# A fused linear-attention and feed-forward layer on eight cores, with the order of its steps on four engines placed anew

### Which function is being tuned?

```python
def step(S, inp):
    q_t, k_t, v_t, g_t, b_t = inp
    S = S * jnp.exp(g_t)[..., None]
    err = v_t - jnp.einsum('bhk,bhkv->bhv', k_t, S)
    S = S + b_t[..., None, None] * (k_t[..., None] * err[..., None, :])
    o_t = jnp.einsum('bhk,bhkv->bhv', q_t, S)
    return (S, o_t)
...
q = _short_conv(hidden_states @ q_w, q_conv_w).reshape(B, T, H, Dk)
k = _short_conv(hidden_states @ k_w, k_conv_w).reshape(B, T, H, Dk)
v = _short_conv(hidden_states @ v_w, v_conv_w).reshape(B, T, H, Dv)
g = (hidden_states @ f_w1 @ f_w2).reshape(B, T, H, Dk)
gk = -jnp.exp(A_log)[:, None] * jax.nn.softplus(g + dt_bias.reshape(H, Dk))
beta = jax.nn.sigmoid(hidden_states @ b_w)
q = _l2norm(q) * Dk ** (-0.5)
k = _l2norm(k)
o = _kda_scan(q, k, v, gk, beta)
gate = (hidden_states @ g_w1 @ g_w2 + g_b2).reshape(B, T, H, Dv)
o = o * jax.lax.rsqrt(jnp.mean(o * o, axis=-1, keepdims=True) + EPS_NORM) * o_norm_w
o = o * jax.nn.sigmoid(gate)
attn = o.reshape(B, T, H * Dv) @ o_w
...
x = fwht(x * SU_ug) / SCALE
x = jax.nn.silu(x @ W_gate.T * (Wscale_ug[INTER:] * SCALE)) * (x @ W_up.T * (Wscale_ug[:INTER] * SCALE))
x = fwht(x * SU_dp) / SCALE
ffn = x @ W_down.T * (Wscale_dp * SCALE)
```

### What does the change do?

The steps and their instructions stay; the order in which GpSimd, TensorE, ScalarE and VectorE issue them is another. The loops run over more values of `i` (TensorE 37 instead of 24), so that more steps have a place of their own, and pairs 0, 1, 6 and 7 have places apart from those of pairs 2 to 5. Two helpers are new.

```diff
+    def later_pair(step, g, *which):
+
+        if 0 < g < GROUPS:
+            step(g, *which)
+
+    def earlier_pair(step, g, *which):
+
+        if 0 <= g < LAST:
+            step(g, *which)
```

TensorE, pairs 2 to 5, the end of an iteration before and its counterpart after (the last four lines of the calls now open the next value of `i`):

```diff
-                of_pairs(2, 5, project_q, i - 1)
...
-                of_pairs(1, 5, x_product, i - 2, 3)
...
-                of_pairs(1, 5, scan_state, i - 3, 3)
...
-                of_pairs(2, 5, project_v, i - 1, 0, 0)
...
-                of_pairs(1, 5, scan_u, i - 3, 3)
...
-                of_pairs(0, 5, turn_v, i - 2, 1)
-                of_pairs(2, 5, r_product, i - 2, 3)
...
-                of_pairs(1, 5, project_v, i - 1, 0, 1)
...
-                of_pairs(2, 5, scan_out, i - 3, 3)
-                of_pairs(1, 5, x_product, i - 2, 4)
...
+                of_pairs(2, 5, turn_v, i - 10, 1)
...
+                of_pairs(2, 5, project_v, i - 9, 0, 1)
...
+                of_pairs(2, 5, scan_out, i - 11, 3)
+                of_pairs(2, 5, x_product, i - 10, 4)
...
+                of_pairs(2, 5, project_q, i - 8)
+                of_pairs(2, 5, x_product, i - 9, 3)
...
+                of_pairs(2, 5, scan_state, i - 10, 3)
...
+                of_pairs(2, 5, project_v, i - 8, 0, 0)
...
+                of_pairs(2, 5, scan_u, i - 10, 3)
...
+                of_pairs(2, 5, r_product, i - 9, 3)
```

More of the change, by code:

```diff
@@ new lines, in _ @@
+                of_pairs(2, 5, key_root, i - 8)
+                if i == 9:
+                    join(1, 4)
+                if i == 15:
+                    scale_first(LAST, 4)
+                if i == 7:
+                    scale_first(0, 2)
+                if i == 14:
+                    scale_second(6, 4)
+                if i == 9:
+                    scale_first(1, 4)
+                if i == 8:
+                    scale_second(0, 4)
+                if i == 14:
+                    own_decay(LAST)
@@ new lines, in _ @@
+                if i == 16:
+                    scale_second(LAST, 7)
+                of_pairs(2, 6, join, i - 8, 5)
+                if i == 8:
+                    join(0, 5)
+                if i == 15:
+                    join(LAST, 5)
+                if i == 14:
+                    join(LAST, 1)
+                if i == 9:
+                    scale_second(1, 4)
+                    join(1, 5)
+                if i == 15:
+                    join(LAST, 6)
+                if i == 10:
+                    output_root(0)
@@ new lines, in _ @@
+                of_pairs(2, 5, scale_first, i - 8, 5)
+                if i == 1:
+                    join(0, 1)
+                if i == 15:
+                    scale_first(LAST, 5)
+                if i == 11:
+                    output_root(1)
+                if i == 4:
+                    scale_first(0, 1)
+                if i == 13:
+                    own_decay(6)
+                if i == 9:
+                    key_root(1)
+                if i == 14:
+                    join(6, 6)
@@ new lines, in _ @@
+            for i in range(37):
+                if i == 11:
+                    scan_u(0, 3)
+                if i == 10:
+                    x_product(0, 4)
+                if i == 17:
+                    scan_out(6, 3)
+                of_pairs(2, 5, turn_v, i - 10, 1)
+                if i == 16:
+                    r_product(6, 3)
+                of_pairs(2, 5, project_v, i - 9, 0, 1)
+                if i == 18:
+                    scan_state(LAST, 3)
+                if i == 10:
+                    sums_of_squares(1)
+                if i == 17:
+                    x_product(LAST, 5)
+                of_pairs(2, 5, scan_out, i - 11, 3)
+                of_pairs(2, 5, x_product, i - 10, 4)
+                if i == 12:
+                    out_product(0)
+                if i == 10:
+                    r_product(0, 4)
+                if i == 15:
+                    project_g(LAST, 0)
+                if i == 16:
+                    ffn_rotate()
+                if i == 11:
+                    x_product(1, 4)
+                    half_scores(1)
+                if i == 16:
+                    half_scores(6)
+                    x_product(6, 4)
+                if i == 11:
+                    scan_out(0, 3)
+                of_pairs(2, 5, half_scores, i - 10)
+                if i == 17:
+                    half_scores(LAST)
+                if i == 9:
+                    project_v(0, 0, 1)
+                if i == 11:
+                    r_product(1, 4)
+                if i == 10:
+                    project_gate(0)
+                of_pairs(2, 5, r_product, i - 10, 4)
+                if i == 12:
+                    scan_out(1, 3)
+                if i == 1:
+                    project_k(0, 0, 1)
+                if i == 13:
+                    out_product(1)
+                if i == 16:
+                    r_product(6, 4)
+                of_pairs(2, 5, sums_of_squares, i - 9)
+                if i == 15:
+                    sums_of_squares(6)
+                if i == 10:
+                    x_product(0, 5)
+                    turn_keys(0, 0)
+                if i == 11:
+                    x_product(1, 5)
+                if i == 10:
+                    r_product(0, 5)
+                of_pairs(2, 5, x_product, i - 10, 5)
+                of_pairs(2, 5, project_g, i - 8, 0)
+                if i == 17:
+                    r_product(LAST, 5)
+                of_pairs(1, 5, r_product, i - 10, 5)
+                if i == 7:
+                    project_g(1, 0)
+                of_pairs(2, 5, pair_scores, i - 9)
+                if i == 15:
+                    pair_scores(6)
+                of_pairs(2, 5, out_product, i - 12)
+                of_pairs(2, 5, project_gate, i - 10)
+                if i == 9:
+                    pair_scores(0)
+                if i == 11:
+                    project_gate(1)
+                of_pairs(1, 5, turn_half, i - 10)
+                if i == 17:
+                    turn_half(LAST)
+                if i == 16:
+                    sums_of_squares(LAST)
+                    pair_scores(LAST)
+                if i == 5:
+                    low_rank_b()
+                if i == 18:
+                    scan_u(LAST, 3)
+                if i == 10:
+                    turn_half(0)
+                if i == 16:
+                    x_product(6, 5)
+                if i == 9:
+                    sums_of_squares(0)
+                if i == 14:
+                    project_g(6, 0)
+                if i == 17:
+                    output_sums(6)
+                if i == 15:
+                    project_g(LAST, 1)
+                of_pairs(1, 5, project_g, i - 8, 1)
+                of_pairs(2, 5, scores, i - 9, 1)
+                if i == 9:
+                    scores(0, 1)
+                    project_v(0, 1, 0)
+                of_pairs(2, 5, x_half, i - 10)
+                if i == 17:
+                    x_half(LAST)
+                if i == 1:
+                    project_g(0, 1)
+                of_pairs(2, 5, output_sums, i - 11)
+                if i == 12:
+                    output_sums(1)
+                if i == 10:
+                    pair_scores(1)
+                if i == 16:
+                    project_gate(6)
+                if i == 10:
+                    scores(1, 1)
+                if i == 17:
+                    ffn_gate_up(1)
+                if i == 16:
+                    r_product(6, 5)
+                if i == 15:
+                    project_v(6, 1, 0)
+                if i == 17:
+                    r_half(LAST)
+                if i == 10:
+                    x_half(0)
+                if i == 18:
+                    scan_out(LAST, 3)
+                if i == 10:
+                    project_v(1, 1, 0)
+                if i == 4:
+                    project_q(0)
+                if i == 18:
+                    output_sums(LAST)
+                    ffn_turn_back(0)
+                if i == 15:
+                    project_v(6, 1, 1)
+                if i == 10:
+                    turn_keys(0, 1)
+                if i == 14:
+                    project_g(6, 1)
+                    project_k(6, 0, 0)
+                if i == 11:
+                    x_half(1)
+                if i == 9:
+                    project_v(0, 1, 1)
+                if i == 0:
+                    low_rank_g()
+                if i == 15:
+                    scores(6, 1)
+                if i == 17:
+                    turn_keys(LAST, 0)
+                of_pairs(2, 6, turn_keys, i - 10, 0)
+                if i == 16:
+                    ffn_gate_up(0)
+                if i == 11:
+                    turn_keys(1, 0)
+                if i == 15:
+                    project_k(LAST, 0, 0)
+                if i == 9:
+                    project_k(1, 0, 0)
+                if i == 11:
+                    output_sums(0)
+                    turn_keys(1, 1)
+                if i == 15:
+                    project_k(LAST, 0, 1)
```

(330 more changed lines are left out.)

1962 lines of the change are left out of this document (738 added, 1224 removed).

### Where does the old version spend its time?

One profiled execution on the slowest core, in us unless ns is written; L12 is line 12 of the kernel. 1 busy time (PEld: TensorE's weight loads), 2 busy tenths in 40 slices (PEclk: granted clock), 3 DMA queues, 4 the chain that ended last, 5 costly groups with the idle time before them and its releaser, 6 DMA issues.

```text
span 379.1 us, 19616 instructions; the slowest of 8 cores (370.2 to 379.1 us)
## 1 busy us (share of the span) xinstructions
PE 328.6 (87%) x8520; PEld 235.0 (62%) x8520; DVE 235.9 (62%) x584; ACT 201.9 (53%) x425; POOL 224.0 (59%) x227
## 2 busy tenths in 40 slices
PE   0694798899999899978999989989999999799875
PEld 0351357566756685657766766576567767678864
DVE  3446747867693879447885986578638862442281
ACT  1289335695466644914586558547685444214521
POOL 2316369868666975476667766777478865632000
PEclk9998578999999998989999999999899958957999
DMA  7962000040004000400031003000020000000000
GB/s 182 326 226 70 3 3 7 3 144 3 3 4 145 6 3 2 144 2 5 4 100 48 4 5 123 23 5 5 2 73 3 7 2 3 5 4 2 2 1 16
DMA packets 5413, 16.33 MB, mean 43 GB/s; under 512 B 848, under 2 KB 1744, under 8 KB 4944
## 3 DMA queue, kind: packets, MB, share of 16 engines
q1 hardware_dynamic: 4464, 14.48, 12.1%
q10 hardware_dynamic: 864, 0.60, 0.6%
HBM read 14.94 MB, written 0.13 MB: 40 GB/s over the span
## 4 chain that ended last, share of the span: by engine, by line
PE 71%; DVE 11%; issue 8%; ACT 8%; DMA 1%; POOL 0%; ACTq 0%; DVEq 0%; POOLq 0%
PE ps L712 8%; PE ps L702 7%; PE ps L842 5%; PE ps L827 5%; PE ps L901 5%; PE ps L782 4%; PE ps L884 4%; PE ps L694 3%; PE ps L914 3%; DVE v L1998 2%; PE ps L753 2%; PE ps L941 2%; PE ps L963 2%; PE ps L723 2%; PE ps L734 2%
## 5 line engine op out<-in xcount | busy, mean ns | idle before, releaser
L385 POOL TENSOR_TENSOR kq<-kq,level_matrices 128x640 f32<-128x640 f32 x48 | 65.3, 1361 | 40.2 <-PE ps L803 20.9
L398 POOL TENSOR_TENSOR k<-k,level_matrices 128x512 f32<-128x512 f32 x48 | 53.9, 1122 | 40.6 <-PE ps L782 36.7
L1989 DVE SCALAR_TENSOR_TENSOR k<-ps,wa,k 128x511 f32<-128x511 f32 (+2 forms) x48 | 35.0, 738 | 19.5 <-ACT k L1482 19.3
L1998 DVE SCALAR_TENSOR_TENSOR v<-ps,wb,v 128x511 f32<-128x511 f32 (+2 forms) x48 | 35.7, 744 | 13.0 <-ACT v L1488 12.5
L1548 ACT ACTIVATE u<-ps 128x256 f32<-128x256 f32 x32 | 12.3, 385 | 49.2 <-PE ps L901 49.1
L712 PE MATMUL ps<-xnT,wb 128*128 128x512 f32 x64 | 35.5, 657 | 2.5 <-DVE v L1998 2.3
L702 PE MATMUL ps<-xnT,wa 128*128 128x512 f32 x64 | 35.6, 651 | 0.1
L782 PEld LDWEIGHTS ps<-kq,k 128*32 128x32 f32 x2048 | 22.1, 115 | 16.5 <-issue 13.9
L827 PE MATMUL ps<-t_q,level_matrices 32*32 32x16 f32 x2048 | 25.0, 183 | 5.6 <-issue 4.7
L842 PE MATMUL ps<-r_q,level_matrices 32*32 32x16 f32 x2048 | 25.0, 183 | 4.6 <-issue 2.4
L827 PEld LDWEIGHTS ps<-t_q,level_matrices 32*32 32x32 f32 x2048 | 21.5, 109 | 11.7 <-issue 9.1
(11 more groups left out here) (166 smaller groups left out, 782.2 us busy)
## 6 DMA issues: line engine op xcount, KB each, us to landing
wa<-in_rows_a SPq DMA_DIRECT2D x8, 652.0 KB, 6.6
wb<-in_rows_b SPq DMA_DIRECT2D x8, 392.0 KB, 4.1
wc<-in_o_w SPq DMA_DIRECT2D x8, 256.0 KB, 4.7
d<-in_w_gate SPq DMA_DIRECT2D x1, 1024.0 KB, 14.0
d<-in_w_up SPq DMA_DIRECT2D x1, 1024.0 KB, 16.4
w_down<-in_w_down SPq DMA_DIRECT2D x1, 1024.0 KB, 20.4
small<-in_small_w SPq DMA_DIRECT2D x1, 280.0 KB, 6.8
k_hat<-in_x SPq DMA_DIRECT2D x2, 128.0 KB, 3.3
```

Of the source, the lines that this page charges most:

```text
L385: pool.tensor_tensor(second, second, before(g, l)[:, :, 0].unsqueeze(2).broadcast_to([P, n, run]), ALU.mult)\
L398: pool.tensor_tensor(first, first, after.unsqueeze(3).broadcast_to([P, PAIR, SEQ >> l, run]), ALU.mult)\
L1989: dve.scalar_tensor_tensor(to, pj_at["k", g, e][:, 0:SEQ - n], wa[g % 2][:, at:at + 1], to, ALU.mult, ALU.add).then_inc(sem[f"k_taps{e}"], 1)
L1998: dve.scalar_tensor_tensor(to, pj_at["v", g, e][:, 0:SEQ - n], wb[g % 2][:, at:at + 1], to, ALU.mult, ALU.add).then_inc(sem[f"v_taps{e}"], 1)
```

### What were the times without the change?

| what | value |
|---|---|
| median of the timed runs | 379.58 us (378.59 to 380.57) |
| the profiled execution's own time | 381.0 us |
| span of the profiled core (core 1) | 379.1 us |
| spans of the eight cores | 370.2 to 379.1 us |
| TensorE busy | 328.6 us, 87% |
| VectorE, ScalarE, GpSimd busy | 235.9, 201.9, 224.0 us |
| mean granted TensorE clock, core by core | 0.928 to 0.959 |
| share of the chain that ended last | TensorE 71%, VectorE 11%, ScalarE 8%, issue 8% |

### Did it help?

Faster: a run takes 3.2% less time than it did.

The kernel with the new order takes 369.37 us, the one before 382.08 us in the same comparison. The ratio is 0.968, with a 95% interval of 0.963 to 0.974: about 12 us faster. Some executions of every kernel here are slower, often with one die (four of the eight cores) at a lower clock: the ratios compare the others, the clock in the profile of start_new (0.90 on one die, 0.93 on the other) is not read, and the profile of oth_mid is such a slower execution too, though with 0.94 and 0.95 on its dies.

What follows compares the result with a forecast made beforehand. The prediction took TensorE to bound the kernel and summed 379.6 us less 3 for the start and 0.5 for the middle to about 376 us, 8 times in 10 between 369 and 383 us.

Steps and rivals of the forecast that it cites:

- The bound: Whole kernel: TensorE bounds it, 328.6 us busy of a 379.1 us span, and no other engine sets the pace.
- The middle wins 0 to 2 us, or loses as much: Pairs 2 to 5, 80 to 300 us: mostly a rotation on TensorE, 0 to 2 us either way, 0.5 in the sum.
- The clock: TensorE's granted clock, 0.67 from 40 to 60 us: a dip more or less moves the end by several us.
- The start makes 3 us: Start: step sizes begin some 3 us earlier through a sooner exponential, 2 to 4 us on the path, 3 in the sum.
- The tail stays: End: same steps with small swaps, and the same chain of waits after 364 us; no gain counted.
- The way to the other side: TensorE: one short wait per level and pair, 14 us less the start's 3, about 390 us; slower by over 2%: 0.07.

Runs made afterwards that it cites:

- start_new: The kernel before with the calls of the first 85 us, on all four engines, in the new order: ratio 1.002.
- oth_mid: The kernel before with only the calls of GpSimd, ScalarE and VectorE from 85 to about 260 us in the new order: ratio 1.020.

### Why the direction was right and the size too small

The forecast was 376 us from 379.6 us, a gain of 3.5 us; the kernel takes 369.4 us and gains about 12 us. That lies inside the forecast's range of 369 to 383 us, at its edge, but not by the forecast's sum, all of whose terms were off: with one part of the order new at a time, the start gained nothing that could be measured where 3 us were counted, the middle some 7 us where 0.5 were, and the end some 4 us where none were. The bound was right: TensorE is busy for 87% of the span before and after, and no other engine comes near.

**The main cause.** From 85 us on TensorE is idle for less of the time and is granted its full clock (2.4 GHz, where half clock is 1.2) for more of it. It takes the matched order of all four engines. With the new order only between 85 and about 260 us, on all engines, the kernel took 0.981 of the old time. With it on TensorE alone there, 1.000; on the other three alone, 1.020. With the whole change, from 85 us to 75 us before the end (the middle), TensorE's idle time fell from 12.8 to 8.6 us and its time at half clock from 15.8 to 2.1 us (mean of eight cores).

**"The middle wins 0 to 2 us, or loses as much" is the step that failed.** With the new order from 85 to about 260 us alone the kernel gained some 7 us. Three things were missed. First, only one named wait was looked at, 3.2 us for the right side, and it was read as one of the middle: 2.5 us of it lay in the last pairs, behind 318 us, and 0.7 us in the middle. The waits that the middle did have were many and small, mostly under 0.7 us each time: 0.47 us before level 5's r product in each of four pairs, 0.6 us before a scan state, 0.5 us before a scan product. The change took 4.2 us of idle time out of the middle. Second, the order was costed on TensorE alone and as a mere rotation with a filler more here and less there. What TensorE waits for is set by where the other three engines have the answer in their lists, and the two halves were worth nothing apart. Third, the clock had no term, as told next.

**The clock was put down as something that comes and goes.** The forecast named it as worth several us either way, beside the sum. It belongs in the sum, since here it moved with the waits. When waits of at most 1.4 us each were put into the new kernel, and its idle time in the middle rose by 10.6 us, half-clock time in the middle rose from 2.1 to 28.2 us, and the kernel from 369.3 to 388.1 us. So 19 us were paid for 11 us of idle time. Where TensorE's own order in the middle was the new one both times, and only the other three engines' order was new or old, it was idle for 9.2 or 11.6 us and at half clock for 1.3 or 9.4 us. In the comparisons, the mean clock of the eight cores was 0.943 over seven executions of the old kernel and 0.953 over nine of the new one, with mean core times of 372.8 and 362.8 us. This makes 42.5 us at half clock (2 x 0.057 x 372.8) before and 34.1 us after, worth at most 4.2 of the 10.0 us, since half speed costs at most half of the time spent at it; by this estimate the rest, 5.8 us or more, is idle time. The Trainium skill, in "TensorE: Matmul & The Clock Gate", section "A second HAM failure mode: psum-queue depth-cycling", tells of a kernel whose many short idles between groups of matmuls made the clock go back and forth; by that rule, these traces agree: before, no gap from 85 us to the last pair was over 2.3 us, and the clock fell to half in every core, for 14 to 34 us.

**"The start makes 3 us" failed too.** The forecast had the exponential for the step sizes, and with it TensorE's value product, sooner. The exponential did come 2.7 us sooner, at 32.2 us. But VectorE now runs two value taps ahead of the step sizes, which start at 35.9 us where they started at 35.1, and the third tap stands behind them still: the value product started 0.9 us sooner. TensorE's idle time up to the end of pair 0 fell from 25.9 to 22.6 us, yet the low clock grew from 18.8 to 21.4 us, and this part went from 103.8 to 104.6 us. With the first 85 us alone in the new order the ratio was 1.002.

**"The tail stays" holds only for the last 34 us.** They took 33.8 us before and 34.1 after. But the last two pairs' new places reach back to 262 us, and the stretch of pair 6 took 36.7 us where it had taken 42.9. With the steps from 262 us on alone in the new order the ratio was 0.990, some 4 us (interval 0.981 to 0.998).

**The way to the other side** was to be new short waits at each level, at about 390 us. It did not come with this change, but the kernel with such waits put in took 388.1 us.

Left open: which wait a given fall of the clock follows. Moving one projection in two pairs left 4.0 us less at half clock, about as much as two executions with the same order differ from 85 to 255 us (3.7 us), and changed the time by nothing that could be measured. The idle time in sum does not decide it either: with the new order on the other three engines alone, in the one execution traced, TensorE was idle for 15.4 us in the middle, more than the 12.8 us before, and at half clock for 13.2 us, less than 15.8. About half of the idle time saved in the middle, 2.2 of 4.2 us, lay inside blocks of equal small matmuls, where the profile shows nothing that TensorE waited for; no run tells why these gaps shrank.

### What carries over to other kernels?

Where one engine sets the pace, as TensorE here with 94% of the middle busy, add up all its idle time in that stretch and half of its time at half clock, over all cores: this sum, and not the longest named wait, bounds what a new order can win there. Ask for the waits of that stretch alone, as a total over the whole span can lie elsewhere. Cost an order on all engines together, since a new place on one is only as good as the place of the answer on another; here neither half of a matched pair was faster by itself. When two ends of a span change apart from the middle, join the old and the new order at a point in time and measure the parts: here three runs placed 0.002, -0.019 and -0.010.

### What did the runs show that had not been expected?

- Added waits of at most 1.4 us each, with 10.6 us more idle time in the middle, raised the time at half clock in the middle from 2.1 to 28.2 us.
- With one projection moved by a few places in four pairs, TensorE waited once for 3.2 us, in every core, for a PSUM bank shared in turn, and the kernel was 2.4% slower: moving a step changes the banks of the steps that it passes.
- Low clock moved about rather than vanished in the start: 0.67 from 40 to 60 us before, 0.66 from 60 to 80 us after.
